# A graph transformer on one core: the residual kept in SBUF, slots gathered by row lists, a reordered row loop

### What does this kernel compute?

```python
xn = layernorm(x)
# layer 0: two SAGE convolutions beside a linear attention
x = x + sage2(relu(sage1(xn)))  + mix0(xn)     # sage(h): mean_over_edges(h) @ Wl.T + bl + h @ Wr.T
# layer 0: mixture of 8 experts, each row goes to its best one
xf = layernorm(x)
scores = softmax(xf @ Wg + bg)
sc, idx = top1(scores)
out = zeros_like(xf)
for e in range(8):
    h = relu(xf @ W1[e] + b1[e]) @ W2[e] + b2[e]      # 512 -> 256 -> 512
    out = where(idx == e, h, out)
x = x + out * sc
# layer 1
xn = layernorm(x)
qk = xn @ W_qk.T
q, k = elu(q) + 1, elu(k) + 1
kv = k.T @ xn
mix1 = (q @ kv) / (q @ k.sum(0) + EPS)
x = x + gcn2(xn) + mix1
# layer 1: causal attention and 8 experts, all of them weighted by a gate
```

### What was edited?

Four parts. (1) x is loaded once into `XR` in four pieces, the r2 sums stay there, and the a2 sums go to a second resident array `X1`, which the third loop also uses; the stores and loads of `x_r2`, `x_one` go. The first expert weights and the biases take other places and are loaded after the a2 products. (2) The normalized rows are stored in their own order (`Xn`, with one row of zeros behind), and instead of scattering them, a list of the rows of each slot is made by ten one-hot products on TensorE (`iv`); GpSimd then gathers each slot by its list. The counts over the tiles are made by shifted additions on VectorE, not by 20 products. (3) The ring of gathered result rows has six tiles in place of three, and ScalarE's order in the third loop is changed. (4) Wqk1 is split in four pieces by ScalarE and VectorE inside that loop, and no longer by GpSimd after it; the additions to the diagonal of the edge matrix move ahead of the slot loop.

```diff
@@ -771,20 +787,20 @@
                 sp.dma_start(view[i], ring[r][:]).then_inc(x_out[r], 16)
             sp.wait_ge(ones_ready, 2)
-            for n in range(SLOTS):
-                sp.dma_start(Xs[128 * n:128 * n + 128, :], zeros[:]).then_inc(moe_placed, 16)
+            sp.dma_start(Xn[N:N + 1, :], zeros[0:1, :]).then_inc(moe_placed, 16)
             completed(sp, ("y1", NT - 1))
             load_transposed("Wl2")
             completed(sp, ("r1", FB - 1, 2))
-            sp.wait_ge(moe_placed, 16 * SLOTS)
-            for e in range(E):
-                sp.dma_start(W1all[:, e, :, :], natural(L0_ffn_W1[e])).then_inc(moe_placed, 16)
+            for i in (NT - 2, NT - 1):
+                x_stored(sp, ("xmix", i))
+            xap = xa.rearrange("(t p) d -> p t d", p=TILE)
+            for r, part in enumerate(PARTS):
+                t0, t1 = part[0], part[-1] + 1
+                sp.dma_start(XR[:, t0:t1, :], xap[:, t0:t1, :]).then_inc(x_in[r], 16)
+            sp.dma_start(WgP[0].lo32[:], natural(L0_ffn_Wg)).then_inc(moe_in[0], 16)
+            sp.dma_start(bgB[0][:], row(L0_ffn_bg)).then_inc(moe_in[0], 16)
             sp.wait_ge(a1_ready, 3 * FB)
             load_transposed("Wr2")
-            completed(sp, ("y2", NT - 1))
-            xbv, xcv = (a.rearrange("(t p) d -> t p d", p=TILE) for a in (xb, xc))
...
@@ -803,16 +819,14 @@
                                 also(i - 1)
                         load_tile(stage, i + WIDE - 1, src_, ring)
-            stream("xr2", "xmix", xav, xbv, xw, lambda i: carried(sp, ("r2", i)))
-            sp.dma_start(WgP[0].lo32[:], natural(L0_ffn_Wg)).then_inc(moe_in[0], 16)
-            sp.dma_start(bgB[0][:], row(L0_ffn_bg)).then_inc(moe_in[0], 16)
-            for i in range(NT - WIDE, NT):
-                x_stored(sp, ("xr2", i))
+            completed(sp, ("r2", NT - 1))
             for e in range(E):
                 sp.dma_start(W2all[:, e, :, :], natural(L0_ffn_W2[e])).then_inc(moe_placed, 16)
-            stream("xa2", "xr2", xbv, xcv, xw2, lambda i: carried(sp, ("a2", i)),
-                   lambda i: sp.wait_ge(ln_xnf, lnno[(1, i)] + 1))
+            xnv = Xn[0:N, :].rearrange("(t p) d -> t p d", p=TILE)
+            for i in range(NT):
+                r, n = out_no[("xn", i)]
+                sp.wait_ge(ln_xnf, lnno[(1, i)] + 1)
+                sp.dma_start(xnv[i], xnS[:, i, :]).then_inc(x_out[r], 16)
             def load_experts(s, W1, W2):
@@ -829,36 +843,30 @@
                 return v.rearrange("(a e) n -> a (e n)", a=1).broadcast_to((128, w))
...
+            for e in range(E):
+                sp.dma_start(W1all[:, e, :, :], natural(L0_ffn_W1[e])).then_inc(moe_placed, 16)
             sp.dma_start(B1all[:].rearrange("p e n -> p (e n)"), over_parts(L0_ffn_b1, E * HID)).then_inc(moe_placed, 16)
+            carried(sp, ("a2", NT - 1))
             sp.dma_start(B2all[:].rearrange("p e n -> p (e n)"), over_parts(L0_ffn_b2, E * D)).then_inc(moe_placed, 16)
-            def load_slot(n):
-                sp.dma_start(xs[n % NXS][:], Xs[128 * n:128 * n + 128, :]).then_inc(rows_in[n % NXS], 16)
-            sp.wait_ge(scattered, 16 * NT)
-            for n in range(NXS):
-                load_slot(n)
-            for n in range(SLOTS + 3):
-                if n + NXS < SLOTS:
-                    completed(sp, ("xA", n))
-                    load_slot(n + NXS)
-                if n >= 3:
-                    carried(sp, ("xD", n - 3))
-                    r = (n - 3) % NXS
-                    sp.dma_start(Ys[128 * (n - 3):128 * (n - 2), :], ysl[r][:]).then_inc(ys_out[r], 16)
+            for n in range(SLOTS):
+                carried(sp, ("xD", n))
+                sp.dma_start(Ys[128 * n:128 * (n + 1), :], ysl[n % NXS][:]).then_inc(ys_out[n % NXS], 16)
             load_transposed("Wqk1")
             xdv = xd.rearrange("(t p) d -> t p d", p=TILE)
-            stream("xm0", "xa2", xcv, xdv, xm, lambda i: sp.wait_ge(x2_done, i + 1),
-                   lambda i: sp.wait_ge(ln_xnf, lnno[(2, i)] + 1))
+            for i in range(NT):
+                r, n = out_no[("xm0", i)]
+                sp.wait_ge(x2_done, i + 1)
+                sp.dma_start(xdv[i], X1[:, i, :]).then_inc(x_out[r], 16)
             load_transposed("Wqk0")
             completed(sp, ("k2", NT - 1))
             load_unit("gW1a", natural(L1_gnn_W1[:, 0:D]))
             xev, xfv = (a.rearrange("(t p) d -> t p d", p=TILE) for a in (xe, xf))
+            for i in range(NT - WIDE, NT):
+                x_stored(sp, ("xm0", i))
             for i in range(NT + 1):
                 if i < NT:
                     if i >= 2:
                         x_stored(sp, ("xq", i - 2))
...
-            pool.wait_ge(routed, 2)
-            for t in range(NT):
-                pool.indirect_dma_start(out=Xs[:], out_offset=bass.IndirectOffsetOnAxis(ap=pos[:, t:t + 1], axis=0),
-                                        in_=xnS[:, t, :], in_offset=None).then_inc(scattered, 16)
+            pool.wait_ge(routed, 3)
+            pool.wait_ge(moe_placed, 16)
+            for i in range(NT - WIDE, NT):
+                x_stored(pool, ("xn", i))
+            for n in range(SLOTS):
+                if n >= NXS:
+                    completed(pool, ("xA", n - NXS))
+                pool.indirect_dma_start(out=xs[n % NXS][:], out_offset=None, in_=Xn[:],
+                                        in_offset=bass.IndirectOffsetOnAxis(ap=idx[:, n:n + 1], axis=0))\
+                    .then_inc(rows_in[n % NXS], 16)
             def x_plus_acc(s, i):
...
@@ -1010,26 +1029,31 @@
                 x_landed(pool, (("xm0", "xm1")[s], i))
                 pool.tensor_tensor(xm[i % WIDE][:], xm[i % WIDE][:], acc[:, i, :], ALU.add).then_inc(x2_sum, 1)
+            def row_taken(t):
+                if t % NYG < NXS:
+                    return rows_in[t % NYG], 16 * (len(range(t % NYG, SLOTS, NXS)) + t // NYG + 1)
+                return taken_in[t % NYG - NXS], 16 * (t // NYG + 1)
             def gather(t):
-                if t >= NXS:
-                    pool.wait_ge(x2_done, t - NXS + 1)
-                pool.indirect_dma_start(out=yg[t % NXS][:], out_offset=None, in_=Ys[:],
+                if t >= NYG:
+                    pool.wait_ge(x2_done, t - NYG + 1)
+                pool.indirect_dma_start(out=yg[t % NYG][:], out_offset=None, in_=Ys[:],
                                         in_offset=bass.IndirectOffsetOnAxis(ap=pos[:, t:t + 1], axis=0))\
-                    .then_inc(taken_in[t % NXS], 16)
+                    .then_inc(row_taken(t)[0], 16)
             for r in range(NXS):
                 pool.wait_ge(ys_out[r], 16 * len(range(r, SLOTS, NXS)))
             completed(pool, ("xD", SLOTS - 1))
             carried(pool, ("xD", SLOTS - 1))
-            for t in range(NXS):
+            for t in range(NYG):
                 gather(t)
             for i in range(NT):
                 pool.wait_ge(ln_hi, NT + i + 1)
                 pool.tensor_tensor(xn2.lo[:, i, :], xnm[i % 2][:], xn2.hi32[:, i, :], ALU.subtract)\
                     .then_inc(xn2_lo, 1)
-                if i + NXS < NT:
-                    gather(i + NXS)
-            split("Wqk1")
+                if i + NYG < NT:
+                    gather(i + NYG)
             pool.wait_ge(xn2_lo, NT)
...
                                          ACT.Relu), key)
+            def qk_high(b):
+                if b == 0:
+                    act.wait_ge(unit_in[1], unit_no["Wqk1"][1])
+                act.activation(WB.hi[:, b, :], WB.lo32[:, b, :], ACT.Copy).then_inc(pair_hi, 1)
             ln_sqrt(2, 0)
             for i in range(NT + 1):
-                if i + 1 < NT:
-                    ln_sqrt(2, i + 1)
+                if i >= 1:
+                    ln_T_hi(2, i - 1, xnT)
                 if i < NT:
                     act.wait_ge(ln_xnf, lnno[(2, i)] + 1)
                     act.activation(xn2.hi[:, i, :], xnm[i % 2][:], ACT.Copy).then_inc(ln_hi, 1)
-                if i >= 1:
-                    ln_T_hi(2, i - 1, xnT)
+                if i + 1 < NT:
+                    ln_sqrt(2, i + 1)
+                if 0 <= i - QKAT < FB:
+                    qk_high(i - QKAT)
+            act.wait_ge(xn2_lo, NT)
             for i in range(NT):
                 act.wait_ge(k_min, i + 1)
                 act.activation(kx[i % 3][:], kx[i % 3][:], ACT.Exp).then_inc(k_exped, 1)
...
                 x_landed(dve, ("xr2", i))
                 completed(dve, ("r2", i))
-                drain(dve.tensor_tensor(xw[i % WIDE][:], xw[i % WIDE][:], bank(("r2", i))[0:TILE, :], ALU.add), ("r2", i))
+                drain(dve.tensor_tensor(XR[:, i, :], XR[:, i, :], bank(("r2", i))[0:TILE, :], ALU.add), ("r2", i))
             def a2_x(i):
-                x_landed(dve, ("xa2", i))
                 completed(dve, ("a2", i))
-                drain(dve.scalar_tensor_tensor(out=xw2[i % WIDE][:], in0=bank(("a2", i))[0:TILE, :],
```

(188 more changed lines are left out.)

41 lines of the change are left out of this document (15 added, 26 removed).

### What did one profiled run look like?

The page is one execution under the profiler, slowest core; times in us unless marked ns, Lnnn a source line. Parts: engine busy times, 40 slices in busy tenths (PEclk is TensorE's granted clock), DMA queues, the critical chain, the costliest instruction groups (busy, mean ns, idle before and its releaser), DMA issues.

```text
span 1820.0 us, 19749 instructions
## 1 busy us (share of the span) xinstructions
PE 1516.3 (83%) x7207; PEld 1208.3 (66%) x7207; DVE 883.3 (49%) x1616; ACT 515.9 (28%) x1079; POOL 329.9 (18%) x215
## 2 busy tenths in 40 slices
PE   2788987799986849229899998989799999999993
PEld 2666865577765736117888886766567778788883
DVE  5522343685522312354754136649765643256562
ACT  2322212671100112112321331336545553311010
POOL 4000001001100020254501123011301124023321
PEclk9989998899997869659999999999799999899997
DMA  5100255102024343430121011210000001011102
GB/s 155 34 2 0 86 199 172 73 24 94 25 91 172 126 115 116 138 101 0 37 72 53 24 47 60 69 38 1 1 1 1 24 1 48 1 35 46 46 29 96
DMA packets 62968, 111.53 MB, mean 61 GB/s; under 512 B 7532, under 2 KB 15776, under 8 KB 62614
## 3 DMA queue, kind: packets, MB, share of 16 engines
q1 hardware_dynamic: 58390, 105.06, 17.6%
q0 software_dynamic: 4480, 5.14, 1.1%
HBM read 74.49 MB, written 35.68 MB: 61 GB/s over the span
## 4 chain that ended last, share of the span: by engine, by line
PE 62%; DVE 15%; DMA 12%; ACT 4%; issue 4%; POOL 1%; SPq 0%; DVEq 0%; ACTq 0%; POOLq 0%
PE PS L2382 13%; PE PS L2384 13%; PE PS L2383 13%; PE PS L2978 4%; PE PS L2632 3%; PE PS L2633 3%; DMA yg<-y_slots,pos 2%; PE PS L2789 2%; PE PS L2569 2%; PE PS L2806 2%; DMA x_r<-xw 2%; DMA x_mix<-xq 1%; DVE chmax L2271 1%; PE PS L2957 1%; DMA out_dram<-xm 1%
## 5 line engine op out<-in xcount | busy, mean ns | idle before, releaser
L2978 PE MATMUL PS<-P,VX 125*128 125x250 f32 (+3 forms) x352 | 126.8, 443 | 0.0
L2271 DVE TENSOR_REDUCE chmax<-PS 125x1 f32<-125x500 f32 (+2 forms) x144 | 76.0, 547 | 59.4 <-PE PS L2911 29.5
L1561 ACT ACTIVATE P<-PS 125x250 f32<-125x250 f32 (+3 forms) x176 | 73.7, 431 | 97.6 <-PE PS L2967 57.8
L2646 PE MATMUL PS<-y_hi,AT 125*125 125x512 f32 x200 | 83.3, 416 | 8.9 <-DVE xw L1906 6.5
L1154 ACT ACTIVATE LNS<-LNS 125x1 f32<-125x1 f32 x50 | 10.1, 203 | 261.8 <-DVE LNS L1601 261.8
L2911 PE MATMUL PS<-KA,QA 128*125 128x500 f32 (+2 forms) x144 | 75.7, 555 | 9.6 <-DVE chmax L2271 4.5
L2647 PE MATMUL PS<-y_lo,AT 125*125 125x512 f32 x200 | 81.9, 409 | 0.0
L2957 PE MATMUL PS<-QA,KA 128*125 128x250 f32 (+1 forms) x176 | 77.9, 443 | 2.0 <-ACT P L1561 2.0
L925 POOL TENSOR_TENSOR WA_hi<-WA_was,zero 128x2048 fp32r<-128x2048 f32 x6 | 22.1, 3677 | 311.1 <-PE PS L2569 110.0
L1351 ACT ACTIVATE hE_was<-PS,cols 128x500 f32<-128x500 f32 (+1 forms) x48 | 29.3, 610 | 160.4 <-PE PS L2384 160.4
L1975 DVE SCALAR_TENSOR_TENSOR acc<-PS,gate,acc 125x512 f32<-125x512 f32 x70 | 52.6, 751 | 41.9 <-PE PS L2384 41.8
(11 more groups left out here) (491 smaller groups left out, 4334.1 us busy)
## 6 DMA issues: line engine op xcount, KB each, us to landing
mW_was<-in_L_ffn_W_dram SPq DMA_DIRECT2D x16, 512.0 KB, 4.0
x_t<-in_x_dram SPq DMA_DIRECT2D x20, 250.0 KB
x_slots<-zeros SPq DMA_DIRECT2D x17, 256.0 KB, 3.1
xs<-x_slots SPq DMA_DIRECT2D x17, 256.0 KB, 2.9
y_slots<-ysl SPq DMA_DIRECT2D x17, 256.0 KB, 2.0
W1all<-in_L_ffn_W_dram SPq DMA_DIRECT2D x8, 512.0 KB, 8.4
W2all<-in_L_ffn_W_dram SPq DMA_DIRECT2D x8, 512.0 KB, 6.7
x_mixed<-x_t SPq DMA_DIRECT2D x10, 250.0 KB
```

Of the source, the lines that this page charges most:

```text
L1561: drain(act.activation(P[g % NP][:, off:w], bank(key)[0:TILE, off:w], ACT.Exp), key)
L2271: ins = dve.tensor_reduce(chmax[:, a, i, q:q + 1], bank(key)[0:TILE, 0:piece_width(i, q)], AX_X, ALU.max)
L2646: pe.matmul(out_, a, p.hi[:, j, :], start=(j == 0), stop=False)
L2978: ins = pe.matmul(o[:, off:w], VX[:, b, j, DH * a:DH * a + 2 * DH], P[g % NP][:, off:w], start=(j == 0), stop=(j == last_key(c)))
```

### How long did it take before?

| what | us |
|---|---|
| median of 3 runs | 1815.22 (1814.62 to 1818.84) |
| the profiled execution | 1821.71 |
| its span in the trace | 1820.0 |
| PE (TensorE matmul) busy | 1516.3 (83%) |
| DVE (VectorE) busy | 883.3 (49%) |
| ACT (ScalarE) busy | 515.9 (28%) |
| POOL (GpSimd) busy | 329.9 (18%) |
| share of the chain that ended last | PE 62%, DVE 15%, DMA 12%, ACT 4%, issue 4%, POOL 1% |

### What was expected?

The prediction took TensorE to wait in three stretches for data that go out to memory and come back; 24 + 9 + 17 = 50 us of gain, a few perhaps lost, gave 1768 us, range 1753 to 1789.

### Did it help?

Change in run time: -4.0%.

| what | before | after |
|---|---|---|
| median of 4 runs, us | 1817.03 | 1745.56 (1743.86 to 1748.35) |
| ratio, 95% interval | | 0.9595 [0.9576, 0.9614] |
| the profiled execution, us | 1821.71 | 1743.86 |
| its span, us | 1820.0 | 1742.1 |
| DMA on the chain that ended last | 12% | 6% |

The kernel is 4.05% faster, 71 us by the medians. The two traces differ by 77.9 us: the profiled execution of before was 4.7 us over its median and that of after 1.7 us under its own, so the differences between the traces are some 6 us too large in all.

The account below looks back on a forecast made before the run.

Parts of the forecast that it names:

- the three places: Stretches between 480 and 816 us where TensorE waits for data: x in layer 0, the routing, the third loop; 24, 9, 17 us.
- x kept in SBUF: Between the halves of layer 0: gain 12 + 6.5 us idle and about 5 us of low-clock matmuls, 24 us.
- Routing by lists: From one-hot choice to first slot: 33 us becomes about 24, with a gather of 7 to 8 us; gain 9 us.
- The late expert weights: Before the first slot: 7 MB loaded after the aggregation, at 323 GB/s, land at nearly the same moment.
- The slot loop: Expert slots after the routing: the loop stays bound by TensorE, at 4.1 us a slot.
- The slower end that was named: Slot loop: gathers, three outstanding, land at 8 us a slot; loop grows 66 us, kernel about 1831 us; slower 0.04.
- The row loop: Third loop, first row gather to k2 products, 740.5 to 815.8 us: gain 17 us from ring and weight split.
- the pieces of the weight: Third loop: the VectorE pieces of the weight's split, moved inside the loop, cost 1 us.
- The ring of six: Third loop: six outstanding gathers instead of three give 4.3 us a tile, paced by VectorE; 10 us less.
- The split of the weight: End of the third loop: GpSimd's split moves inside the loop; 8 us less, less 1 us for VectorE pieces.

### Why was the prediction wrong?

Forecast were 1768 us with a range of 1753 to 1789, measured 1745.56 us. The direction and the three places were right; the gain was 71 us in place of 50, and most of what was missing lies in one place. The main cause of the outcome is that three waits of TensorE went: for x on its way through memory between the two halves of layer 0 (26.8 us in the traces), for rows scattered to slots and loaded again (13.0 us), and for the tiles of the row loop (33.9 us), which was held up by gathers of result rows and, close below them, by the order of ScalarE's instructions. The third gave twice the 17 us that were forecast.

- **x kept in SBUF: right, a little small.** Forecast 24 us, 26.8 us in the trace. TensorE, busy for 11.5 of 30 us from 540 to 570 us before, is busy for all 30. The cause was given as the round trip of x, behind the second-layer weights. With only the second-layer weights moved out from in front of the loads of x the kernel before gained 8.2 us: about a third of the gain is the tile of x behind 4 MB of weights (10.75 us against 4.24 us, and 4.1 us for their issues). That the rest comes from x staying resident is read from the traces; no run undid it by itself.
- **Routing by lists: right, a little small.** Forecast 9 us, 13.0 us in the trace. The gather of the first slot landed 4.8 us after its issue began, where 7 to 8 us were put in. That the lists are the cause is read from the traces; no run put the scatters back. The late expert weights were no limit: in the trace TensorE's wait for the first slot ends with the gather, and the DMA engines moved 376 GB/s from 600 to 616 us, above the 323 GB/s of the forecast.
- **The slot loop: right.** TensorE stays its limit; from the first slot to the first row gather it took 76.7 us before and 76.8 after. The slower end that was named, slot gathers too late for the 4.1 us that TensorE needs for a slot, did not come about: three outstanding, they landed in 3.2 to 4.8 us.
- **The row loop: the step that failed.** The prediction put the pace of the loop down to three outstanding gathers alone and forecast 4.3 us a tile with six, paced by VectorE, for which neither a row nor a busy time was given: 10 us less, or 9 us with 1 us for the pieces of the weight. Measured were 3.03 us a tile without a piece and 3.93 us with one, and 21.3 us less between the first and the last x2 step. (The 51 us that it took for ten tiles are nine steps, 5.6 us each.) VectorE does set the pace of the changed kernel, but at 3.03 us. Two things were left out. The larger is ScalarE's order, which is part of the change and was put at nothing: with the old order alone put back a tile takes 4.39 us and the kernel 13.3 us more, the largest effect of any single part tried. VectorE then waited 8.9 us, in seven waits of up to 1.3 us, for a high part that stood behind the next tile's square root. Six gathered tiles alone, in the kernel before, gained 10.5 us, and there too a tile took 4.39 us as soon as gathers and x no longer held it up. That this is close to the 4.3 us forecast does not make the forecast right, as the changed kernel does not run in that order. The ring of six, on which the whole 10 us were put, is worth 6.5 us when it is taken away alone (6.8 us in the trace); both taken away cost 19.1 us.
- **The second omission: x in the row loop.** With the ring and the order both put back, the stretch from the first row gather to the first k2 product takes 59.7 us, where it took 75.6 before. Of these 15.9 us, 4.5 lie in the first gather (9.75 against 5.20 us), 4.4 in the pace, and 7.0 behind the last tile, which is the split. For the first two the sum had no term. What is left of the change to explain them is x, no longer loaded in this loop beside the gathers; this is by exclusion, as no run passed x through memory in the changed kernel. As a limit of its own x counted for little: with six gathered tiles in the kernel before VectorE waited 1.9 us for it, and 11.3 us for ScalarE.
- **The split of the weight: right in kind.** Forecast 8 us, less 1 us for its pieces. The time behind the last x2 step fell by 8.1 us. Given back to GpSimd the split cost 4.4 us in the trace: 6.6 us behind the loop, less 2.7 us for pieces that lengthened the loop, and 0.5 us in the first gather; in the total these 4.4 us are not clear of the noise. The pieces are dearer than was put in, since VectorE is full.

So of the 17 us that the row loop gave beyond its forecast, 12 lie in the pace between the x2 steps (21.3 us against 9), and 4.5 in the first gather.

Open is a gain of 3.3 us ahead of all this. Most of it arises between 425 and 432 us, in a wait of TensorE that no instruction in the trace ends (3.29 us before, 1.17 us after), and in the ten small products behind it (2.18 against 1.22 us). From 427 to 431 us the DMA engines moved 348 GB/s before and 127 GB/s after; that the first expert weights, no longer loaded at this place, are the reason is only argued, no run was made on it.

### What carries over to other kernels?

A row loop over several engines has its limits in layers: here the gathers, at 5.6 us a tile, then the order of ScalarE's instructions, at 4.39 us, with x through memory close beside it, and VectorE's own work, at 3.03 us. Price each layer from the trace as if those above it were gone, and take the gain of a change down to the first layer that it leaves; one part alone gives little when another stands close behind. To tell which of two is the limit, look at the waits of the engine that both feed: a long row of transfers in the chain cost it only 1.9 us here. Look at an engine with 30% of busy time too: in order of issue, a short operation for the next tile, put ahead of the long ones for this tile, makes this tile wait for the next one's data, and it also decides how many tiles one memory round trip carries.

### What was not expected of the hardware?

VectorE's x2 step (125 x 512, two inputs from SBUF) takes 0.75 us, but 1.76 us where a GpSimd subtraction had begun just before it. From the timeline of the changed kernel with ScalarE's old order:

```profile
708.39 1.30 POOL L1053 TENSOR_TENSOR xn_lo<-xnm,xn_hi 125x512 fp32r<-125x512 f32 x1 [2.22 <-ACT xn_hi L1415]
708.48 1.76 DVE L2142 SCALAR_TENSOR_TENSOR X<-yg,gred,X 125x512 f32<-125x512 f32 x1
```

The Trainium skill, in "SBUF — State Buffer", section "SBUF: two separate sides", says that a VectorE operation with two SBUF inputs and a GpSimd operation that reads SBUF share a port pair, and that the one that starts first holds it for its whole length; the trace agrees: the step, begun 0.09 us behind the subtraction, ends 0.55 us after it. In the five kernels with ScalarE's old order one of the ten x2 steps took 1.75 to 1.76 us; in the changed kernel and the two others with the new order none took over 0.751 us. So about 1 us of what the order is worth is this.

The indirect gathers also landed sooner where no loads of x ran beside them: the first of the row loop in 9.75 us with three loads of x issued just ahead of it (9.95 us in the kernel before with six tiles), and in 5.2 to 5.8 us in the changed kernel and its four variants. That the loads are the reason was not tested by themselves.
